# A decoder on eight cores: one attention unit's work ahead of the turning of the first tile's X

## What was changed

`AT_01` says after which unit the side steps of the second tile run. A second list, `AT_01_TURN`, has one other entry: the turning of the first tile's X and its copy come after unit 3 instead of unit 2. TensorE and ScalarE take the new list, VectorE and GpSimd keep the old one. So TensorE issues the scores of unit 3 and the weighing of unit 0 ahead of the turning, with the query projection directly behind the turning; ScalarE issues the weights of unit 3 ahead of the copy to XT.

```diff
 AT_01 = (1, 2, 3, 4, 4, 5, 5, 1, 1, 2, 3, 4, 6, 7, 10)
+AT_01_TURN = (1, 2, 3, 4, 4, 5, 5, 1, 1, 3, 3, 4, 6, 7, 10)
...
# TensorE
-            attention(0, 1, [lambda: key_stack(0), lambda: key_stack(1), nothing, values1, nothing, nothing, weight_sums] + to_second(0) + lead(1, 0) + to_second(1)[:1], AT_01)
+            attention(0, 1, [lambda: key_stack(0), lambda: key_stack(1), nothing, values1, nothing, nothing, weight_sums] + to_second(0) + lead(1, 0) + to_second(1)[:1], AT_01_TURN)
...
# ScalarE
-            attention(0, 1, [lambda: copy_keys(0), lambda: copy_keys(1), nothing, nothing, nothing, nothing, nothing] + to_second(0) + [nothing, nothing] + to_second(1)[:1], AT_01)
+            attention(0, 1, [lambda: copy_keys(0), lambda: copy_keys(1), nothing, nothing, nothing, nothing, nothing] + to_second(0) + [nothing, nothing] + to_second(1)[:1], AT_01_TURN)
```

## The computation

```python
# L0 self-attention: q, k rms-normed and roped; weights = square(scores), causal
x = layernorm(x + L0_attn(x))         # "X", tile 0 = rows 0..127, tile 1 = rows 128..255
# L0 cross-attention: q from X, k and v from ctx, softmax over the keys
x = layernorm(x + L0_xattn(x, ctx))
# L0 feed-forward (ternary weights, convolution), then layer 1:
# local attention, cross-attention, feed-forward with 8 experts
```

## The kernel as it stood

| | us |
|---|---|
| median of 3 runs | 187.2 (187.06 to 187.88) |
| the profiled execution | 187.18 |
| its span on the slowest core | 185.4 (the cores: 184.7 to 185.4) |

### Profiler output for the unedited kernel

One profiled execution on the slowest core, in us unless ns is written; L12 is line 12 of the kernel. 1 busy time (PEld: TensorE's weight loads), 2 busy tenths in 40 slices (PEclk: granted clock), 3 DMA queues, 4 the chain that ended last, 5 costly groups with the idle time before them and its releaser, 6 DMA issues.

```text
span 185.4 us, 4373 instructions; the slowest of 8 cores (184.7 to 185.4 us)
## 1 busy us (share of the span) xinstructions
PE 164.4 (89%) x1629; PEld 104.4 (56%) x1629; DVE 138.7 (75%) x356; ACT 103.3 (56%) x235; POOL 92.8 (50%) x131
## 2 busy tenths in 40 slices
PE   6997969688999979999998778999999999999990
PEld 4476656454764657756877533444554566753580
DVE  7777574729779976897567886589899799859804
ACT  3167785342591473774733568889677663036720
POOL 8945744799523711000002527977877698038302
PEclk9999999999999999999999999999999999999997
DMA  4999999300000000000000000000000000000000
GB/s 84 223 223 269 339 352 340 132 5 0 4 4 0 0 0 5 0 0 4 0 4 4 0 0 0 5 0 0 0 5 0 0 0 4 0 0 2 4 0 28
DMA packets 2182, 9.45 MB, mean 51 GB/s; under 512 B 241, under 2 KB 1010, under 8 KB 1906
## 3 DMA queue, kind: packets, MB, share of 16 engines
q1 hardware_dynamic: 2018, 9.05, 16.9%
q10 hardware_dynamic: 144, 0.13, 0.4%
HBM read 9.05 MB, written 0.13 MB: 50 GB/s over the span
## 4 chain that ended last, share of the span: by engine, by line
PE 65%; DVE 20%; ACT 8%; issue 3%; POOL 2%; POOLq 0%; ACTq 0%; DVEq 0%
PE PS L980 8%; PE PS L563 4%; DVE NMW L2263 3%; PE PS L523 3%; PE PS L970 3%; PE PS L478 3%; PE PS L995 2%; PE PS L971 2%; DVE NMP L1854 2%; PE PS L572 2%; PE PS L1104 2%; PE PS L494 2%; PE PS L467 2%; PE PS L952 2%; PE PS L527 2%
## 5 line engine op out<-in xcount | busy, mean ns | idle before, releaser
L2263 DVE TENSOR_REDUCE NMW<-PS 128x1 f16<-128x512 f32 x32 | 20.7, 687 | 6.4 <-PE PS L952 5.8
L1233 ACT ACTIVATE AREA<-PS,LN_LIFT 128x512 f32<-128x512 f32 (+1 forms) x24 | 14.6, 634 | 18.1 <-PE PS L527 10.9
L1734 POOL TENSOR_TENSOR VP<-VP,AREA 128x512 f32<-128x512 f32 x16 | 20.4, 1277 | 6.7 <-ACT AREA L1462 6.1
L1462 ACT ACTIVATE AREA<-PS,LN_LIFT 128x512 f32<-128x512 f32 x32 | 20.3, 686 | 4.2 <-PE PS L971 3.9
L1854 DVE TENSOR_REDUCE NMP<-PS 128x4 f16<-128x512 f32 (+2 forms) x24 | 14.4, 626 | 4.7 <-PE PS L495 4.6
L1590 POOL TENSOR_TENSOR SM<-SM,powm 128x1 f32<-128x1 f32 (+1 forms) x11 | 6.6, 601 | 20.9 <-DVE SM L1795 20.8
L1589 POOL TENSOR_TENSOR SM<-SM,powm 128x1 f32<-128x1 f32 x2 | 1.1, 549 | 30.4 <-DVE SM L1795 30.4
L980 PE MATMUL PS<-AREA,VX 128*64 128x256 f32 x128 | 15.5, 385 | 0.0
L1730 POOL TENSOR_TENSOR VP<-AREA 128x512 f32<-128x512 f32 x8 | 10.1, 1266 | 6.7 <-ACT AREA L1462 6.6
L563 PE MATMUL PS<-AREA,VP 128*32 128x128 f32 (+1 forms) x288 | 12.4, 269 | 0.8 <-POOL AREA L1597 0.8
L970 PE MATMUL PS<-AREA,KHL 128*128 128x512 f16 x32 | 12.2, 383 | 0.9 <-ACT AREA L1455 0.9
(11 more groups left out here) (382 smaller groups left out, 436.3 us busy)
## 6 DMA issues: line engine op xcount, KB each, us to landing
W<-in_w SPq DMA_DIRECT2D x1, 3460.0 KB, 28.0
W<-in_w SPq DMA_DIRECT2D x1, 1888.0 KB, 18.5
AREA<-in_convrows SPq DMA_DIRECT2D x1, 768.0 KB, 12.8
AREA<-in_w SPq DMA_DIRECT2D x1, 512.0 KB, 7.6
R<-in_rows SPq DMA_DIRECT2D x1, 512.0 KB, 9.8
W<-in_w SPq DMA_DIRECT2D x1, 416.0 KB, 13.1
W<-in_w SPq DMA_DIRECT2D x1, 283.0 KB, 28.5
W<-in_w SPq DMA_DIRECT2D x1, 259.0 KB, 6.3
```

Source lines behind the costliest of these rows:

```text
L1233: f(PN[:, n % RING, 0:HG * nq], bank(4 + n % 2, 0, HG * nq), func, scale=scale, bias=bias).then_inc(*did("p"))
L1462: f(PX[:, c % 2, kt, :], bank(3 + (NK * c + kt) % 2), ACT.Exp, scale=float(XD) ** -0.5, bias=LN_LIFT[:]).then_inc(*did("px"))
L1734: g_.tensor_tensor(XS[:, c % 2], XS[:, c % 2], PX[:, c % 2, kt], ALU.add).then_inc(*did("xadd" if kt == NK - 1 else None))
L2263: v.tensor_reduce(NMW[:, c, m:m + 1], bank(1 + n % 2 if n else 3), AX.X, ALU.max, negate=True).then_inc(*did("xmax"))
```

## A guess before measuring

It took the chain from the projection over ScalarE and VectorE to bound the stretch, with TensorE in the chain from the query stack to about 33 us. Sum: 187.2 - 0.1 to 0.2 = 187.1 us, range 186.5 to 187.6.

## Timing with the edit

Run time went up by 0.58%.

The changed kernel takes 188.24 us (median of 20 runs, 187.27 to 190.02), the kernel before 187.23 us. The ratio is 1.0058, 95% interval 1.0041 to 1.0075: slower by 0.6%.

The account below looks back on a forecast made before the run.

Parts of the forecast that it names:

- That idle time would only move: First layer's second query tile: PE work taken out of the chain shows as more idle time, so 0.61 us is not kept.
- the 0.61 us: Fourth unit's scores and first unit's weighing, 0.26 and 0.35 us behind the turning, moved into TensorE's 1.47 us wait for X.
- the prediction's own slow rival: ScalarE's squares start late and delay the copy of XT by up to 0.6 us: 187.8 us; slower had chance 0.03.
- That the projection starts 0.17 us earlier: Query projection at 26.57 us: its release would come at 26.40, as the two moved pieces delay it by only 0.17 us.
- That this 0.17 us passes to the query stack: 0.17 us can pass, as TensorE is in the chain from the query stack at 27.91 to about 33 us.
- The forecast way to slower: ScalarE's squares end at 25.97, 0.05 us before the turning; if late, XT's copy slips up to 0.6 us: 187.8 us, slower 0.03.

## Looking back

### Why the prediction was wrong

**The main cause.** The change made the kernel slower by 0.6% because TensorE's granted clock fell to half behind it. The work that moved, the scores of unit 3 and the weighing of unit 0, had filled the time behind the turning (transposing) of X. Moved ahead, it left 1.59 to 1.80 us of TensorE work in the 3.3 us from 24.2 to 27.5 us, against 2.27 to 2.31 us before (on cores whose X comes 0.6 us later, in the stretch that much later). In the profiled execution two of eight cores then ran at a granted clock of 0.50, the 1.2 GHz level, from 27.5 to 34 us, and ended at 187.9 and 188.0 us where a core with the same work in that stretch ended at 185.0. 15 of 19 executions had at least one core with a fall, and the metric is the slowest core. With 12 matmuls of no use put ahead of the turning, and nothing else altered, the stretch held 2.43 us of work or more, no core's clock fell and the changed kernel took 187.28 us instead of 188.24. The same filler in the kernel before changed nothing (187.15 against 187.14 us). The 188.24 us were measured apart from the others, beside 187.23 us for the kernel before; but with the new order on TensorE alone, measured beside them, 8 of 10 executions had a fall, and none of eight with the filler added. What in the stretch matters, its total of work or how its waits lie, the runs cannot tell. The Trainium skill, page "TensorE: Matmul & The Clock Gate", section "What's actually happening", says that the clock is set by how busy TensorE has lately been, and that the monitor's window runs free of the kernel's start. The runs agree with the first, as added work alone ended the falls. That of two cores with equal work in the stretch one fell and one did not fits the second, which no run here shows.

**That idle time would only move.** The prediction said that the 0.61 us taken out from behind the turning would show as idle time ahead of the projection and ahead of the query stack, and so cost nothing. The first half held: on a core without a fall TensorE now waits 0.90 us for X, 0.37 us for XT and 0.45 us for HL (its weight loads 0.56 instead of 0.20 us for XT, and 0.64 instead of 0.31 us for HL). The second half, that this costs nothing, is the step that failed. It priced idle time by the chain alone and took the clock as given, as the granted clock was 0.994 to 1.0 in the profile before. What it put at nothing cost a core about 1.5 us in a short fall (most at 186.4 or 186.5 against 184.9) and 3.0 us in a long one, and the median about 1.0 us (188.24 against 187.28 with the filler). No rival was a fall of the clock, and the range ended at 187.6 us, below the 187.8 us of the prediction's own slow rival. There was a hint: one of the three runs before took 187.88 us, and the 7 of 30 later executions of that kernel in which one core's clock fell took 187.7 to 187.9 us.

**That the projection starts 0.17 us earlier.** It held: 26.37 instead of 26.57 us, 0.20.

**That this 0.17 us passes to the query stack.** It did not: the stack started 0.12 us later. The prediction followed the moved work on TensorE and on ScalarE but not one engine further. ScalarE's earlier squares let GpSimd mask unit 3 about 1 us earlier, at 25.91 us, beside VectorE's key stacks. One of the four stacks then took 0.86 instead of 0.48 us, and HL, behind them on VectorE, came late. With the new order on TensorE alone the masking went back; on six of eight cores the four stacks covered 1.67 instead of 2.06 us, and the query stack started 0.18 us earlier than before, the size forecast. On the other two the masking still began just ahead of the last stack, which took 0.91 us. With the new order on TensorE alone and the filler the kernel took 187.0 us, ratio 0.9974, near the 187.1 us of the forecast. So the path was right for TensorE's half of the change, and ScalarE's half undid it. The Trainium skill, page "GPSIMD Engine Reference", section "8. Key points", says that GpSimd shares its memory interfaces with VectorE and contends with some forms of its instructions. The trace fits it: in all six profiles a key stack that began while the masking ran took 0.86 to 0.92 us instead of 0.48, and where the masking began within the last key stack only the masking was long, 0.85 to 0.97 us. That the memory interface is what they contend for, no run here shows.

**The forecast way to slower.** It was that ScalarE's squares would run into the copy of XT. They did not, on the core that the prediction read: they ended at 25.84 us and the copy started at 26.04, right behind the turning.

### What to carry to other kernels

Before work is pulled into an idle stretch of TensorE, look at the stretch that it leaves: if that becomes thin, the granted clock behind it may fall, as it did here on some cores and in most executions, and one core is enough to set the time. Look at the spread and at every core's clock, not at one good core, and try filler matmuls in the wait, which cost nothing here (187.15 against 187.14 us), as TensorE had to wait anyway. Follow moved work to every engine that it releases, as here a mask that came earlier stretched a VectorE instruction on the chain from 0.48 to 0.86 us.

### What was not expected of the hardware

The falls come in two sizes. On core 6 of the changed kernel the clock was at 0.50 from about 27.4 to 34.2 us, though TensorE was busy from 27.5 us on, which cost 3.0 us of its span (188.0 against 185.0); with TensorE alone on the new list core 2 was at 0.50 from about 27.5 to 30.9 us, which cost 1.6 us (186.1 against 184.5). Equal work up to the fall does not decide it: cores 4 and 6 of one execution agreed to 0.01 us in every engine's busy time in that stretch, and only core 6 fell.
